# A feature-interaction ranker: product ring dealt in tiles, shared feature banks, and score banks of their own for the last four tiles

## The edit

- `full` is one ring of 24 tile blocks (before: 6 steps of 4 blocks each, whatever the number of active tiles); a step takes as many as it has active tiles.
- How far ahead of the addition features and products are made depends on the active tiles: 16 steps for one, 10 for two, 6 for three and four (before: 6 always).
- Steps with one or two active tiles share a feature bank: four steps of one tile, or two steps of two, are spread into one bank and multiplied as a bunch. `products` waits for the whole bunch.
- The second features of the leftover pairs (`left`) are brought five steps ahead of the products (before: in the same step).
- The pooling rows move to the bank of `out8`. Tiles whose accumulator bank is not used again (4 to 7) get `out8` in that bank, the others in the common one; for the former the last stage of the output no longer waits for the key scores of the tile before.
- The `maxima` of VectorE and the `exp_weights` of ScalarE come one step later.
- `JOIN`, `BESIDE` (352 steps in place of 316), `FROM` (334 in place of 305), `Z_RATE` and the share of low weights made by GpSimd with three active tiles (two thirds in place of three quarters) are set anew. Total steps 1027, before 1024. The tile-steps, 2840, are the same.

```diff
@@ -48,12 +48,16 @@
 
 
 
-JOIN = [0, 127, 218, 305, 407, 491, 599, 669]
+JOIN = [0, 129, 222, 308, 405, 511, 619, 672]
 END = [j + KT for j in JOIN]
 NSTEP = max(END)
-FROM = 305
-LA = 6
+FROM = 334
 NF, NH = 6, 7
+AHEAD = {1: 16, 2: 10, 3: 6, 4: 6}
+AHEAD_IN = 5
+LEFT_AHEAD = 5
+LA = max(AHEAD.values())
 NS = 4
 WS, HS = 4, 3
 GAP = 9
@@ -61,18 +65,18 @@
 ZK = 5
 ZT = KEYS // ZK
 ZR = 5
-Z_RATE = {4: 2.4, 3: 2.3, 2: 2.1, 1: 0.9, 0: 5.0}
+Z_RATE = {4: 2.2, 3: 2.0, 2: 2.1, 1: 2.3, 0: 5.0}
 TAIL, TOP, JOINS = 5, 4, 4
 H_UNITS = 3
 
 ATT_STEPS = 16
 ROWS_FIRST = 22
 
-BESIDE = {2: 32, 3: 36, 4: 36, 5: 29, 6: 22, 7: 20, 8: 18, 9: 23, 10: 15, 11: 11,
-          12: 12, 13: 11, 14: 17, 15: 11, 16: 8, 17: 15}
+BESIDE = {2: 32, 3: 39, 4: 37, 5: 27, 6: 23, 7: 24, 8: 25, 9: 28, 10: 17, 11: 8,
+          12: 16, 13: 16, 14: 16, 15: 13, 16: 9, 17: 22}
 BEGIN = {n_: sum(BESIDE[a] for a in range(2, n_)) for n_ in range(2, 19)}
 
-ACC, POOLED, ABANK, OUT8, MISC = 0, 3, 4, 6, 7
+ACC, ABANK, OUT8, POOLED, MISC = 0, 4, 6, 6, 7
 FOLD = 0
 
 
@@ -150,6 +154,10 @@
 BEFORE = {t: max([a for a in range(t) if SLOT[a] == SLOT[t]], default=None) for t in range(BT)}
 
 
+OUT_BANK = [OUT8 if t in BEFORE.values() else ACC + SLOT[t] for t in range(BT)]
 def runs(s):
 
     out, n = [], 0
@@ -183,6 +191,35 @@
 
 
 
+FULL_AT, FULL_FREE = [], []
+at_, holder_ = 0, [None] * (NF * NS)
+for s_ in range(NSTEP):
+    n_ = len(active(s_))
+    at_ = at_ if at_ + n_ <= NF * NS else 0
+    FULL_AT.append(at_)
+    FULL_FREE.append(max([h for h in holder_[at_:at_ + n_] if h is not None], default=None))
+    holder_[at_:at_ + n_] = [s_] * n_
+    at_ += n_
+BUNCH, BUNCH_OF = [], []
+for s_ in range(NSTEP):
+    if not BUNCH or active(s_) != active(s_ - 1) or (len(BUNCH[-1]) + 1) * len(active(s_)) > NS:
+        BUNCH.append([])
+    BUNCH[-1].append(s_)
+    BUNCH_OF.append(len(BUNCH) - 1)
+ISSUE, MADE_AT = [], {}
+for bunch_ in BUNCH:
+    free_ = [FULL_FREE[p] + 2 for p in bunch_ if FULL_FREE[p] is not None]
+    come_ = [j - AHEAD_IN for j in JOIN if 0 < j <= bunch_[0]]
+    at_ = max([bunch_[0] - AHEAD[len(active(bunch_[0]))], ISSUE[-1] if ISSUE else -LA] + free_ + come_)
+    ISSUE += [at_] * len(bunch_)
+    MADE_AT.setdefault(at_, []).extend(bunch_)
 PAIR_BEGIN = [s for s in range(NSTEP) if s % KT % 2 == 0]
 PAIR_END = [min(b + 1, b // KT * KT + KT - 1) for b in PAIR_BEGIN]
 
@@ -210,7 +247,7 @@
 
 def on_pool(r):
 
-    return r % (4 if len(active(PAIR_BEGIN[SPLIT_PAIRS[r]])) == NS else 4) != 0
+    return r % (4 if len(active(PAIR_BEGIN[SPLIT_PAIRS[r]])) == NS else 3) != 0
 
 
 def low_counts(r):
@@ -223,9 +260,10 @@
 
 
     taken, at = set(), {}
+    lefts = {ISSUE[p] - LEFT_AHEAD for p in range(NSTEP) if tile_of(p)[1] == "left"}
 
     def place(key, s):
-        while s in taken or tile_of(s + 1 + LA)[1] == "left":
+        while s in taken or s in lefts:
             s += 1
         taken.add(s)
         at[key] = s
@@ -242,22 +280,23 @@
         split_at[t] = h_at + 1
     for t in range(1, BT):
         prev = BEFORE[t]
-        s = max(split_at[t], END[prev] - LA if prev is not None else JOIN[t] - LA - 16)
+        s = max(split_at[t], ISSUE[END[prev] - 1] + 1 if prev is not None else ISSUE[JOIN[t]] - 16)
         split_at[t] = s
         for u in range(JOINS):
             s = place(("join", t, u), s + 1)
-        assert s < JOIN[t] - LA, (t, s, JOIN[t])
+        assert s < ISSUE[JOIN[t]], (t, s, JOIN[t])
     for u in range(TAIL - H_UNITS):
         place(("tail", 0, H_UNITS + u), 3 * u)
     dots, fin = {}, {}
     s, t, done, credit = 0, 0, 0, 0.0
     zend = {}
     while t < BT:
-        if t not in fin and s >= END[t] + 1 and (t == 0 or s > zend[t - 1]):
-            a = place(("fin", t, 0), s)
-            fin[t] = a + 2
+        a = len(fin)
+        if a < BT and s >= END[a] + 1 and (a == 0 or s > fin[a - 1]) and (
+                a == 0 or OUT_BANK[a] != OUT8 or s > zend.get(a - 1, s)):
+            fin[a] = place(("fin", a, 0), s) + 2
         if t in fin and s > fin[t]:
-            credit = min(credit + Z_RATE[len(active(s + LA))], 8.0)
+            credit = min(credit + Z_RATE[len(active(s + AHEAD[4]))], 8.0)
             n = min(int(credit), KEYS - done)
             credit -= n
             if n:
@@ -280,12 +319,20 @@
     UNITS_OF.setdefault(s_, []).append(key_)
 
 
+LEFT_AT = {}
+for p_ in range(NSTEP):
+    if tile_of(p_)[1] == "left":
+        in_ = max([UNIT_AT["join", t_, JOINS - 1] + 1 for t_ in active(p_) if t_ > 0], default=-LA)
+        LEFT_AT.setdefault(min(max(ISSUE[p_] - LEFT_AHEAD, in_, -LA), ISSUE[p_]), []).append(p_)
 UNIT = {}
 for key_ in [("tail", 0, u_) for u_ in range(H_UNITS)] + [("join", 0, u_) for u_ in range(JOINS)]:
     UNIT[key_] = len(UNIT)
 for s_ in range(-LA, LOOPS):
-    if s_ + LA < NSTEP and tile_of(s_ + LA)[1] == "left":
-        UNIT["left", s_ + LA, 0] = len(UNIT)
+    for p_ in LEFT_AT.get(s_, ()):
+        UNIT["left", p_, 0] = len(UNIT)
     for key_ in UNITS_OF.get(s_, ()):
         UNIT[key_] = len(UNIT)
 
@@ -357,7 +404,7 @@
         hT2 = sb("hT2", [P, NS, GROUPS, P], f32r)
         wins = sb("wins", [P, NS, 2 * GROUPS, P])
         w7 = sb("w7", [P, WS, 2, EMB])
-        full = sb("full", [P, NF, NS * P])
+        full = sb("full", [P, NF * NS * P])
         bsel = sb("bsel", [P, 2, NS * P])
         bt1 = sb("bt1", [P, HID1 // P])
         bt2 = sb("bt2", [P, HID2 // P])
@@ -465,6 +512,15 @@
 
             return slice(n * P, (n + m) * P)
 
+        def shared(p, n, m):
+            at = (p - BUNCH[BUNCH_OF[p]][0]) * len(active(p)) + n
+            return slice(at * P, (at + m) * P)
+        def ring(p, n, m):
+            return slice((FULL_AT[p] + n) * P, (FULL_AT[p] + n + m) * P)
         block = ctx.enter_context(nc.Block())
 
         @block.sync
@@ -564,7 +620,7 @@
                 pool.wait_ge(high, split_steps(p))
                 if split_steps(p) > NH:
                     pool.wait_ge(summed, p - NH + 1)
-                nc.gpsimd.tensor_tensor(crossL[:, p % NH, 0:n], full[:, p % NF, 0:n],
+                nc.gpsimd.tensor_tensor(crossL[:, p % NH, 0:n], full[:, ring(p, 0, len(active(p)))],
                                         crossH[:, p % NH, 0:n].bitcast(f32), ALU.subtract).then_inc(low, 1)
 
             def low_weights(r):
@@ -577,8 +633,9 @@
                 for r, m in enumerate(SPLIT_PAIRS):
                     if PAIR_BEGIN[m] - 3 == s and on_pool(r):
                         low_weights(r)
-                if s + LA < NSTEP and is_split(s + LA):
-                    low_part(s + LA)
+                for p in MADE_AT.get(s, ()):
+                    if is_split(p):
+                        low_part(p)
 
         @block.vector
         def _(dve):
@@ -685,12 +742,12 @@
 
             def products(p):
                 c, kind, m = tile_of(p)
-                dve.wait_ge(spread_i, p + 1)
-                if p >= NF:
-                    if is_split(p - NF):
-                        dve.wait_ge(low, split_steps(p - NF))
+                dve.wait_ge(spread_i, BUNCH[BUNCH_OF[p]][-1] + 1)
+                if FULL_FREE[p] is not None:
+                    if is_split(FULL_FREE[p]):
+                        dve.wait_ge(low, split_steps(FULL_FREE[p]))
                     else:
-                        dve.wait_ge(summed, p - NF + 1)
+                        dve.wait_ge(summed, FULL_FREE[p] + 1)
                 for t in range(BT):
                     if JOIN[t] == p:
                         dve.wait_ge(unit_ev, UNIT["join", t, JOINS - 1] + 1)
@@ -698,14 +755,14 @@
                     dve.wait_ge(unit_ev, UNIT["left", p, 0] + 1)
                     n = len(active(p))
                     last = nc.vector.scalar_tensor_tensor(
-                        full[:, p % NF, cols(0, n)], ps[:, ABANK + p % 2, cols(0, n)],
+                        full[:, ring(p, 0, n)], ps[:, ABANK + BUNCH_OF[p] % 2, shared(p, 0, n)],
                         gate[:, p % KT:p % KT + 1], bsel[:, left_count(p) % 2, cols(0, n)], ALU.mult, ALU.mult)
                 else:
                     g = c + GROUPS * split_index(m)[0]
                     for n, at, w in runs(p):
                         last = nc.vector.scalar_tensor_tensor(
-                            full[:, p % NF, cols(n, w)].rearrange("p (t b) -> p t b", b=P),
-                            ps[:, ABANK + p % 2, cols(n, w)].rearrange("p (t b) -> p t b", b=P),
+                            full[:, ring(p, n, w)].rearrange("p (t b) -> p t b", b=P),
+                            ps[:, ABANK + BUNCH_OF[p] % 2, shared(p, n, w)].rearrange("p (t b) -> p t b", b=P),
                             gate[:, p % KT:p % KT + 1], wins[:, at, g, :], ALU.mult, ALU.mult)
                 last.then_inc(product, 1)
 
@@ -725,7 +782,7 @@
                     if k % ZK == 0:
                         dve.wait_ge(le_in[c % ZR], (c // ZR + 1) * 16)
                     last = nc.vector.scalar_tensor_tensor(
```

(57 more changed lines are left out.)

## The computation

```python
e = stack([tbl_n[ids[:, n]] for n in range(50)], axis=1)          # 1024 x 50 x 300, gathered
def attn_pool(x, mask, w_a, b_a, w_b):
    score = exp((x @ w_a + b_a) @ w_b)
    score = where(mask == 0, PAD, score)
    p = softmax(score, axis=1)
    return einsum('bne,bn->be', x, p[..., 0])
h = concat([attn_pool(e, .., w1, b1, w2), attn_pool(e, .., w3, b3, w4)], 1) @ w5 + b5
f6 = h @ w6 + b6
iu, ju = triu_indices(300, k=1)                                   # 44850 pairs
cross = h[:, iu] * h[:, ju] * (v @ v.T)[iu, ju]
f7 = cross @ w7 + b7                                              # 1024 x 44850 times 44850 x 300
out8 = concat([f6, f7], 1) @ w8 + b8
z = einsum('bu,bku->bk', out8, label_embedding)                   # 1024 x 200 keys, 245.8 MB read
y = relu(relu(concat([z, dense]) @ W1 + b1) @ W2 + b2) @ W3
```

## Baseline

| | |
|---|---|
| measured, 3 runs | 2114.89, 2123.12, 2123.4 us, median 2123.12 |
| profiled execution | 2125.27 us, its span in the profile 2123.5 us |
| busy | TensorE 1776.2 us (84%), VectorE 1674.7 (79%), GpSimd 1334.9 (63%), ScalarE 848.0 (40%) |
| mean DMA rate | 223 GB/s, 473.24 MB |
| first split matmul | between 700 and 750 us |
| chain near 1785 us | `1785.83 1.01 PE ps L1167 x4`: the additions of two tiles in full precision, 1.01 us |
| end of the last addition | 1959.15 us |
| last tile's key scores | from 2032.65 us, for 77.72 us in the chain |
| chain that ended last | TensorE 49%, VectorE 25%, issue 14%, DMA 6% |

### One profiled run, no edit

How to read it: one execution, slowest core, us unless ns; L and a number is a source line. 1 busy time by engine, 2 the same in 40 slices (tenths; PEclk the granted TensorE clock), 3 DMA queues, 4 the chain that set the end, 5 groups by cost and what they waited for, 6 DMA issues and landing times.

```text
span 2123.5 us, 34710 instructions
## 1 busy us (share of the span) xinstructions
PE 1776.2 (84%) x10436; PEld 1467.2 (69%) x10436; DVE 1674.7 (79%) x6380; ACT 848.0 (40%) x2025; POOL 1334.9 (63%) x1163
## 2 busy tenths in 40 slices
PE   0488888889798999999999999999999999987021
PEld 0254555555565999889999999989999887664011
DVE  5588788788885447995499869969996997977977
ACT  3343434435442555545555555455455540000000
POOL 7746555656650898988799989869998970000000
PEclk9789999999999999999999999999999999999555
DMA  6567765655551346874278758758886897988976
GB/s 186 154 190 239 208 177 160 172 159 157 154 152 47 104 147 227 283 253 146 76 256 284 259 193 285 245 176 265 271 266 208 296 322 293 373 316 280 399 274 262
DMA packets 142630, 473.24 MB, mean 223 GB/s; under 512 B 21798, under 2 KB 22095, under 8 KB 142314
## 3 DMA queue, kind: packets, MB, share of 16 engines
q1 hardware_dynamic: 123242, 409.55, 57.4%
q0 software_dynamic: 19200, 61.47, 10.4%
HBM read 470.93 MB, written 0.00 MB: 222 GB/s over the span
## 4 chain that ended last, share of the span: by engine, by line
PE 49%; DVE 25%; issue 14%; DMA 6%; POOL 4%; ACT 3%; SPq 0%; DVEq 0%; POOLq 0%; ACTq 0%
PE ps L1167 15%; PE ps L1156 13%; DVE le L727 8%; PE ps L1160 6%; DVE full L706 6%; PE ps L1130 6%; DVE junkv L596 5%; DMA w<-in_w 5%; PE ps L999 2%; PE ps L1027 2%; PE ps L1095 2%; POOL crossL L567 2%; DVE w7L L715 2%; POOL x L557 1%; DVE full L700 1%
## 5 line engine op out<-in xcount | busy, mean ns | idle before, releaser
L567 POOL TENSOR_TENSOR crossL<-full,crossH 128x512 fp32r<-128x512 f32 (+1 forms) x536 | 654.4, 1240 | 171.2 <-ACT crossH L910 164.9
L706 DVE SCALAR_TENSOR_TENSOR full<-ps,gate,wins 128x512 f32<-128x512 f32 (+3 forms) x894 | 505.4, 569 | 253.1 <-PE ps L1130 150.0
L727 DVE SCALAR_TENSOR_TENSOR le<-le,ps 128x300 f32<-128x300 f32 x1600 | 656.7, 456 | 16.4 <-PE ps L1075 16.4
L1156 PE MATMUL ps<-w7H,crossH 128*128 128x300 f32 x1966 | 561.7, 304 | 18.3 <-DVE w7L L715 16.6
L1167 PE MATMUL ps<-w,full 128*128 128x300 f32 x1748 | 548.6, 439 | 16.5 <-DMA w<-in_w 16.2
L1156 PE MATMUL ps<-w7L,crossH 128*128 128x300 f32 x1966 | 555.8, 300 | 0.0
L910 ACT ACTIVATE crossH<-full 128x512 fp32r<-128x512 f32 (+1 forms) x536 | 319.7, 597 | 454.3 <-DVE full L706 366.9
L1130 PE MATMUL ps<-hT,pick 128*128 128x512 f32 (+3 forms) x1059 | 411.4, 394 | 81.0 <-DVE full L706 66.3
L557 POOL DMA_INDIRECT x<-in_table,idx x400 | 392.3, 981 | 125.9 <-issue 114.6
L1156 PEld LDWEIGHTS ps<-w7H,crossH 128*128 128x128 f32 x1966 | 369.7, 188 | 32.8 <-DVE w7L L715 23.5
L1156 PEld LDWEIGHTS ps<-w7L,crossH 128*128 128x128 f32 x1966 | 370.8, 189 | 14.7
(11 more groups left out here) (100 smaller groups left out, 929.6 us busy)
## 6 DMA issues: line engine op xcount, KB each, us to landing
le<-in_le SPq DMA_DIRECT2D x320, 750.0 KB, 4.6
w<-in_w SPq DMA_DIRECT2D x513, 300.0 KB
x<-in_table,idx POOLq DMA_INDIRECT x400, 3.3
stage<-in_pick SPq DMA_DIRECT2D x1, 1438.0 KB, 6.0
w<-in_w SPq DMA_DIRECT2D x2, 703.1 KB
h<-in_vi SPq DMA_DIRECT2D x1, 710.0 KB, 4.8
h<-in_vj SPq DMA_DIRECT2D x1, 710.0 KB, 6.6
wt<-in_wt SPq DMA_DIRECT2D x1, 512.0 KB
```

What stands on the lines that cost most here:

```text
L567: nc.gpsimd.tensor_tensor(crossL[:, p % NH, 0:n], full[:, p % NF, 0:n], crossH[:, p % NH, 0:n].bitcast(f32), ALU.subtract).then_inc(low, 1)
L706: last = nc.vector.scalar_tensor_tensor(full[:, p % NF, cols(n, w)].rearrange("p (t b) -> p t b", b=P), ps[:, ABANK + p % 2, cols(n, w)].r ...
L727: last = nc.vector.scalar_tensor_tensor(le[:, c % ZR, k % ZK, :], le[:, c % ZR, k % ZK, :], 1.0, ps[:, OUT8, 0:EMB], ALU.mult, ALU.mult, a ...
L1156: nc.tensor.matmul(ps[:, ACC + SLOT[t], 0:EMB], crossH[:, s % NH, cols(n, 1)], w, start=False, stop=False)
```

## On the chip

The kernel now needs 4.9% less time.

The kernel after takes 2015.76 us (median of 4 runs, 2010.93 to 2021.79), the kernel before 2121.09 us beside it; the ratio is 0.9509, 95% interval 0.947 to 0.9549. The profiled execution of after took 2020.03 us, its span is 2018.2 us.

The account below looks back on a forecast made before the run. It took the six-step queue between TensorE and VectorE to bound 150 to 600 us, and the out8 wait and idle the end; 2123 - 45 + 7 - 16 = 2069, predicted as 2068 us, range 2030 to 2106.

Parts of the forecast that it names:

- later split: First stretch: the split starts 29 steps later, some 70 fewer tile-steps, costing 5 to 8 us (7 in the sum).
- tail: The end, from 1880 us: own banks take away the last tile's out8 wait, 16 us; rates about nothing to 10 us.
- first stretch: 150 to 600 us, one to three tiles active: TensorE and VectorE wait for each other through a six-step queue; 45 us won.
- idle term: 150 to 600 us: of TensorE's 62.6 us idle, 45 are taken as won.
- the wait of 16.4 us: The end: VectorE idles for the last tile's out8 behind the tile before's scores; own banks remove it, counted as 16 us.
- The rates: The end: 2.3 keys a step in place of 0.9 fill idle, lower rates postpone keys; about nothing to 10 us.
- the waits for products: 150 to 600 us: TensorE's feature loads wait 98.4 us; products 16 or 10 steps ahead and bunches should mostly end this.
- long stretches of other work in VectorE: 150 to 600 us: the attention puts these into VectorE, and the queue between the engines is only six steps.
- VectorE, nearly as full, keeps the rest from being won: 150 to 600 us: VectorE, busy 380.2 of 450 us, limits the gain to 45 of TensorE's 62.6 us idle.
- From 750 to 1800 us nothing much changes: Middle of the kernel: TensorE is nearly full there, so no gain or loss was put into the sum.

## Afterwards

### Why the prediction was right on the direction and wrong on the size

The change makes the kernel 105 us faster. The forecast was 2068 us, a gain of 55. The direction and the places were right; the terms were not:

| | forecast | measured (profiled executions) |
|---|---|---|
| to the first tile's end, TensorE idle | -45 us (of 62.6 from 150 to 600 us) | -35.4 us |
| the same stretch, TensorE busy | +7 us (later split) | -22.2 us |
| middle, to the last addition | 0 | -5.4 us |
| tail | -16 us | -42.2 us |

Two steps failed. The tail counted only the last wait for a common score bank, and it was worth 38.7 us, not 16. The first stretch counted only idle time as something to win, and TensorE's busy time, put at 7 us more, fell by 22; the idle term itself was taken too high, 45 us where 35 were won.

**The main cause of the 105 us is two things: own score banks for the last tiles, which take 39 us out of the tail, and a better fed TensorE in the first stretch, by ring slack, shared feature banks and a better order beside them, not by a deep run-ahead.** Each was shown by taking it away:

- Score banks of their own: with all tiles back on one bank the kernel took 2058.2 us in place of 2015.8. In the profiled executions (36.0 us apart) the last addition ended at 1893.6 and 1896.2 us, and the tail behind it took 160.7 and 122.0 us. It is the largest single part.
- The queue between TensorE and VectorE: with bunches of one step 11.9 us were lost, and with the ring as six fixed slots and products six steps ahead on top of that another 35.4 us.
- Order and load beside the queue: the maxima one step earlier cost 23.9 us, the old schedule 25.8 us, and the leftover features back in their own step 13.8 us (on the old ring).

These do not add up to 105 and need not, because they lean on each other: the new schedule and rates put alone into the kernel before gave 2117.9 beside 2120.5 us, nothing, while taking the schedule out of the kernel after costs 25.8. Built up in order, the steps measured 2120.5, 2117.9 with the schedule and rates, 2076.9 with the own banks and the later maxima (and the other share of low weights for GpSimd, which was never run apart), 2063.1 with early leftover features, 2027.7 with the new ring and run-ahead, 2015.8 with bunches.

**The tail, the step that was furthest off.** The prediction priced the common bank by the wait of 16.4 us that VectorE's row of key scores shows, once. That is only the last of the gaps. The common bank held back the start of every late tile's scores until the tile before was through and its out8 made, and while steps were still running VectorE went on with products, so no row of waiting shows it: it shows as keys not done. With one bank, from the start of the last key of a tile to the start of the first of the next, from tile 3 on, it took 20.8, 15.6, 15.5 and 18.4 us; with own banks 0.9, 0.4, 1.6 and 0.4. By the last addition 1270 keys were done with one bank and 1320 with own banks. Fifty keys at 0.39 us (the last 200 took 77.6 us) are 19.4 us, and the last pause is 18.0 us longer: 37.4 of the 38.7 us between the two tails. The rates, priced at nothing to 10 us, moved 11 keys (1253 to 1264) and 3.5 us of tail when they and the schedule were changed alone.

**The first stretch, idle time.** The forecast named the waits for products and expected 16 or 10 steps of run-ahead to end them. The waits did end (98.4 us of feature loads waiting became 13.4), but the mechanism was only half right: six steps ahead for any number of tiles took 2017.0 us against 2015.8. What mattered was slack, not depth. In the old ring step s + 6 writes the slot that step s reads, so a product can't be made before that addition is through; with that ring put back VectorE waited 80.1 us for full-precision additions, and that wait disappears with the ring dealt by tiles, where six steps of three tiles take 18 of 24 blocks. The ring and the run-ahead were exchanged together there, so the split between them was not measured over the whole kernel; but from the third tile's joining to the fourth's, where both kernels run six ahead, 220.4 us became 206.6, 13.8 of the 17.3 us by which the first tile ended earlier. With four tiles the new kernel gets its slack the other way: it runs four steps ahead on a ring of six. The Trainium skill, "Perfetto Trace Analysis", section "Optimization Strategy", says that a gap repeating on the engine that should be saturated can mean too little room for the next tile; the trace agrees in part: the 78 waits of about 1 us each stand on VectorE, and TensorE's idle time in the first stretch fell from 138.0 to 122.0 us with the new ring and run-ahead.

The traces also show where this idle time lies. In each of the sixteen half tiles VectorE works some 4.8 us on a chain of small operations, the maxima, and makes no products meanwhile. Inside the sixteen stretches in which ScalarE waits for these chains (75 us in all) TensorE stood idle for 70.6 us before, of 159.4 in the first stretch, and for 28.1 of 124.0 after. With bunches of one it is 32.0, with the old ring and six steps ahead on top 41.3. Most of the rest is the start: up to 130 us TensorE is idle 79.2 us before and 78.2 after. So the prediction's picture, long stretches of other work in VectorE over which the queue runs dry, was right, and the queue was worth what it bridged there.

**The first stretch, busy time.** Nothing in the forecast stood for this. With the new schedule alone TensorE was busy 644.2 us to the first tile's end, in the kernel after 620.0, for the same steps. Bunches gave 18.0 of it: with bunches of one step the same 3156 matmuls kept TensorE busy 638.0 us, and its idle time was no longer than with bunches (122.0 and 124.0 us). Narrow feature matmuls that follow each other into one bank overlap: the 419 of this stretch cover 142.8 us in place of 178.7. The prediction counted bunches as an end of waits.

**The later split was priced about right.** 7 us were taken for it, for 70 fewer split tile-steps; it is 86 (1966 to 1880). At 0.51 us for a tile-step in full precision and 0.41 for a split one that is, by this estimate, some 9 us, and with the new schedule alone TensorE was busy 1765.3 us to the last addition in place of 1754.5, 10.8 more. After, the 47 steps from tile 3's joining to the first tile's end take 129.3 us, and at the 2.05 us a step of before (102.3 us for 50 steps) they would take 96.2. Of these 33 us the 26 steps in full precision are about 10 and the attention's matmuls, which ran earlier before, 18. In exchange tile 3 joins 84.6 us earlier (614.7 against 699.3 us), 35.5 of it with the new schedule alone.

**"VectorE, nearly as full, keeps the rest from being won" was half wrong.** Its fill was not the limit: VectorE went from 380.2 to 396.2 busy us in the 450 from 150 to 600 us. The order was. The move of the maxima and of ScalarE's step behind them by one step gave 20.1 us at the end of the first tile, was listed as part of the change and given no term at all. With it undone TensorE was idle 11.3 us more in the first stretch and busy 8.8 us more (628.8 in place of 620.0), at a lower clock. ScalarE waits 4.8 us for each chain of maxima either way; undone, at two of the sixteen a copy that TensorE needed stood behind that wait, and TensorE stood 6.1 and 6.5 us. That explains some 8 us; the rest is spread over the other half tiles, and its cause was not shown.

**"From 750 to 1800 us nothing much changes" held as a sum**, 5.4 us, but not as an account: the old ring with products six ahead costs 13 us there (1162.9 us from the first tile's end to the last addition, 1149.5 with the new one), and the early leftover features give 8.7 us.

What stays open: the kernel with the own banks, the later maxima, the new schedule, the old ring and late leftover features needs 1171.6 us for the middle, the one with the schedule alone 1161.5. Something in the own banks' earlier key scores, in the share of low weights or in the changed order costs 10 us there on the old ring, and was not run apart.

### What to carry to other kernels

Make the ring longer than the run-ahead: if producer step s + N writes the slot of consumer step s, the two are in lockstep. Slack comes from a longer ring or from running less far ahead; here 16 steps in place of 6 gave nothing more. Look at an engine's busy time as well as its idle time: here a third of the first stretch's gain was matmuls that overlapped better. A shared buffer that serialises tiles is not priced by the wait it shows at the end; count the work left over when the last addition ends (here 50 keys) and the pauses between tiles, because a busy engine hides them. When two engines hand each other a long chain of small operations, look at what stands behind the waiting one in its queue, and put the wait where nothing urgent follows.

### What the runs showed of the hardware

TensorE's two clocks show in one and the same group of 16 matmuls of the output network. In the chain of the kernel after:

```profile
1834.76 2.03 PE ps L1154 x16
...
1928.88 3.80 PE ps L1154 x16
...
2006.38 3.80 PE ps L1154 x16
```

2.03 us while additions still run around it, 3.80 us when it comes after 25 or 68 us in which the chain has TensorE doing nothing; the granted clock of 1896 to 2018 us is 0.56. The ratio of 1.87 is near that of 2.4 to 1.2 GHz. The Trainium skill, "TensorE: Matmul & The Clock Gate", section "What's actually happening", gives these two levels, the lower after idling; by that rule, the trace agrees. So the last output network, within the 13 us behind the last key of either kernel, runs at the lower level.

Less expected: stalls of TensorE came with longer busy time. With VectorE's maxima one step earlier there were 11 us more of gaps and 9 us more of busy time for the same 3156 matmuls, at a granted clock of 0.94 from 300 to 600 us in place of 0.98 and 1.00. How much of the 9 us is the clock the traces don't separate, and the sum of the gaps alone does not set the clock: with bunches of one step it was 0.94 to the first tile's end where the kernel after has 0.95, at 122.0 and 124.0 us of idle time.
